# One exponent instead of two for every second band triplet of the attention

### What is the reference?

```python
scores = jnp.einsum('bhqd,bhkd->bhqk', q, k)
bias = compute_bias(rel_bias_table, s, s)[None]
scores = scores + bias
attn = jax.nn.softmax(scores.astype(jnp.float32), axis=-1).astype(scores.dtype)
out = jnp.einsum('bhqk,bhkd->bhqd', attn, v)
```

### Which lines change?

A band triplet whose number n in the order of triplets is odd keeps its two exponents. One whose n is even gets a single exponent over all its tiles, and that one waits for VectorE's addition to the band tile.

```diff
                     if is_left:
                         scalar.activation(dst[:, :, 0:qw], src[:, :, 0:qw], AF.Exp,
                                           bias=far[:, h:h + 1]).then_inc(expd.h, expd.up())
-                    elif has_band:
+                    elif has_band and n % 2:
                         if k > 1:
                             scalar.activation(dst[:, 1:k, 0:qw], src[:, 1:k, 0:qw], AF.Exp)
                         scalar.wait_ge(bandd.h, bandd.at(bands[n + 1]))
                         scalar.activation(dst[:, 0, 0:qw], src[:, 0, 0:qw], AF.Exp
                                           ).then_inc(expd.h, expd.up())
                     else:
+                        if has_band:
+                            scalar.wait_ge(bandd.h, bandd.at(bands[n + 1]))
                         scalar.activation(dst[:, :, 0:qw], src[:, :, 0:qw], AF.Exp
                                           ).then_inc(expd.h, expd.up())
```

### What did one profiled run look like?

The page is one execution under the profiler, slowest core; times in us unless marked ns, Lnnn a source line. Parts: engine busy times, 40 slices in busy tenths (PEclk is TensorE's granted clock), DMA queues, the critical chain, the costliest instruction groups (busy, mean ns, idle before and its releaser), DMA issues. The chain is left out here.

```text
span 3318.2 us, 53684 instructions; the slowest of 8 cores (3305.2 to 3318.2 us)
## 1 busy us (share of the span) xinstructions
PE 2852.7 (86%) x14456; PEld 1169.8 (35%) x14456; DVE 2139.4 (64%) x3281; ACT 2324.9 (70%) x3215; POOL 618.1 (19%) x827
## 2 busy tenths in 40 slices
PE   0457999999997995899899999999999765799998
PEld 0143434344343442344322222222222234444443
DVE  5789998998996962223044444444454437999893
ACT  3787776766765642344499999999999605777672
POOL 0013443443442300001000000000000002344220
PEclk9989999999998997999899999999999888999999
DMA  7700112112110114433211211211111251111101
GB/s 233 206 20 26 45 39 71 45 39 61 55 39 33 41 62 147 157 104 91 70 25 24 48 24 25 48 24 31 42 25 25 70 197 33 33 46 39 58 27 64
DMA packets 81442, 206.72 MB, mean 62 GB/s; under 512 B 11385, under 2 KB 23801, under 8 KB 79100
## 3 DMA queue, kind: packets, MB, share of 16 engines
q1 hardware_dynamic: 79992, 203.07, 20.6%
q10 hardware_dynamic: 1156, 0.22, 0.0%
HBM read 157.10 MB, written 46.14 MB: 61 GB/s over the span
## 5 line engine op out<-in xcount | busy, mean ns | idle before, releaser
L1392 PE MATMUL p3av<-p3et,p3vx 128*128 128x410 bf16 (+1 forms) x2560 | 601.8, 342 | 0.5 <-ACT p3et L1426 0.5
L667 PE MATMUL f1psA<-T,f1big 128*128 128x512 fp8e4 x2048 | 490.5, 381 | 9.0 <-ACT f1big L881 7.3
L1373 PE MATMUL p3sc<-p3qd,p3kd 64*128 64x410 bf16 (+1 forms) x2560 | 433.5, 337 | 38.9 <-DMA p3qd<-qscr 13.8
L1424 ACT ACTIVATE p3et<-p3sc 128x820 bf16<-128x820 f32 (+1 forms) x432 | 395.7, 916 | 2.0 <-issue 0.3
L872 ACT ACTIVATE f1cv<-f1H,cbsb,cwsb 128x512 f32<-128x512 f32 x256 | 207.8, 812 | 250.4 <-DVE f1H L561 240.7
L1353 DVE TENSOR_TENSOR p3sc<-p3sc,p3strip 128x410 f32<-128x410 f32 (+17 forms) x432 | 201.9, 467 | 278.3 <-PE p3sc L1373 277.6
L1331 DVE RECIPROCAL p3rr<-p3av 64x410 f32<-64x410 f32 (+1 forms) x80 | 217.5, 2718 | 226.2 <-PE p3av L1392 226.2
L931 POOL COPY f1small<-f1H 128x2 f32<-128x2 f32 x224 | 237.8, 1062 | 630.0 <-DVE f1H L561 430.7
L1429 ACT ACTIVATE p3et<-p3sc 128x1230 bf16<-128x1230 f32 (+3 forms) x288 | 316.1, 1226 | 2.1 <-PE p3sc L1373 1.7
L1392 PEld LDWEIGHTS p3av<-p3et,p3vx 128*128 128x128 bf16 x2560 | 179.6, 98 | 345.4 <-issue 284.8
L667 PEld LDWEIGHTS f1psA<-T,f1big 128*128 128x128 f16 x2048 | 191.7, 97 | 259.2 <-issue 47.5
(11 more groups left out here) (172 smaller groups left out, 4371.5 us busy)
## 6 DMA issues: line engine op xcount, KB each, us to landing
f1big<-w SPq DMA_DIRECT2D x64, 512.0 KB, 10.2
f1big<-x SPq DMA_DIRECT2D x64, 256.0 KB, 4.2
x1s<-f1big SPq DMA_DIRECT2D x64, 256.0 KB, 4.0
p2in<-x1s SPq DMA_DIRECT2D x32, 512.0 KB, 4.6
p3kd<-kscr SPq DMA_DIRECT2D x32, 512.0 KB, 7.3
f1xin<-x SPq DMA_DIRECT2D x27, 512.0 KB
p3qd<-qscr SPq DMA_DIRECT2D x32, 256.1 KB, 7.9
kscr<-p2st SPq DMA_DIRECT2D x64, 128.0 KB, 2.3
```

Of the source, the lines that this page charges most:

```text
L667: ins = tensor.matmul(ps, yq[:, 512 * c + 128 * k:512 * c + 128 * (k + 1)], T2[:, 1024 * c + 512 * h:1024 * c + 512 * (h + 1)], start=Fals ...
L1373: ins = tensor.matmul(sc[n % 2][:, 512 * i:512 * i + qw], kd[s][p:p + 64, 128 * kt:128 * (kt + 1)], qd[s][p:p + 64, q0:q0 + qw], start=Tru ...
L1392: ins = tensor.matmul(av[b % 2][:, 0:qw], vx[h % 2][:, 128 * kt:128 * (kt + 1)], et[n % 3][:, QW * i:QW * i + qw], start=(t == 0 and i == ...
L1424: scalar.activation(dst[:, 1:k, 0:qw], src[:, 1:k, 0:qw], AF.Exp)
```

### How fast was the old version?

| | |
|---|---|
| median of three executions | 3317.52 us (3316.76 to 3324.7) |
| the profiled execution, its own time | 3319.73 us |
| its span, slowest core | 3318.2 us |
| spans of the eight cores | 3305.2 to 3318.2 us |
| mean granted TensorE clock, by core | 0.961 to 0.965 |
| TensorE busy over the span | 2852.7 us (86%) |
| ScalarE busy | 2324.9 us (70%) |
| VectorE busy | 2139.4 us (64%) |

### Did it help?

Change in run time: +0.87%.

| | before | after |
|---|---|---|
| executions compared | 3316.76, 3317.52, 3321.88, 3324.7 us | 3347.67, 3350.28 us |
| ratio, 95% interval | | 1.0087 [1.0062, 1.0111] |
| span of the profiled execution, slowest core | 3318.2 us | 3346.1 us |
| spans of the eight cores | 3305.2 to 3318.2 us | 3327.0 to 3346.1 us |
| attention, first to last start of a score matmul, by core | 982.3 to 983.5 us | 1009.4 to 1010.9 us |

The change makes the kernel slower, by some 29 us.

A forecast was written before the change was run, and what follows sets the result against it. The prediction took ScalarE to set the pace in the attention. 216 even band triplets losing 0.09 us each, 19 us in all, gave 3336 us, 8 times in 10 between 3317 and 3350; slower by over 0.3% had 0.65.

The forecast's parts named there:

- ScalarE sets the pace of the attention, TensorE waits for nothing else, and an exponent less is worth 0.06 us: Attention: scores start about 0.14 us after an exponent ends; one instruction less saves some 0.06 us, 13 us over half the band triplets.
- The wait comes to bear only on wide additions and costs 0.2 us at full width: Even band triplets: single exponent starts behind VectorE's addition, losing 0.2 us for a 0.59 us addition, about nothing for 0.39 us.
- The loss isn't won back: Behind each even band triplet: the next even one's scores start only when this exponent has ended, so its addition is later too.
- An even triplet loses 0.09 us on average, 19 us in sum: Even band triplets: with a mean addition of 0.467 us each loses about 0.09 us, 19 us over 216.
- The other side, an exponent that starts at once and runs at 1.09 us, so that the time ends at 3305 us: Even band triplets, counter-case: wide ones lose nothing, narrow ones gain, up to 13 us in all, ending at 3305 us.

### Why was the prediction right in its direction and short in its size?

The main cause of the measured outcome: a single exponent over all tiles of a band triplet can't start before VectorE has added the bias to the band tile, and for wide additions that is later than ScalarE comes free. The loss is 27 us in the attention, which went from 983 to 1010 us on every core. It is shown from both sides. With the same single exponents but additions of 14 columns, 0.18 us instead of up to 0.59, the attention took 973 us, 10 less than before. With two exponents kept and only the wait put ahead of both, it took 1024 us, 41 more than before.

The prediction was 3336 us in a range of 3317 to 3350; the changed kernel took 3347.67 and 3350.28, the upper end of that range, and the ratio to before is 1.0087 [1.0062, 1.0111]. The loss was forecast at 19 us and is 27 in the attention. Point by point (an even triplet is one that got the single exponent; in two of the five blocks of a head the last triplet ahead of the band has only two tiles):

- *ScalarE sets the pace of the attention, TensorE waits for nothing else, and an exponent less is worth 0.06 us.* Right but for one place, behind the two-tile triplets (below). Where the addition is short enough a merged triplet takes 1.09 us instead of 1.15, 64 times in the changed kernel and nearly everywhere with the additions cut. The Trainium skill, Perfetto Trace Analysis, "Optimizing Scalar/DVE Operations", puts the engine-busy overhead of one more ScalarE instruction on PSUM at about 51 ns; the traces are near it, with 0.06 us.
- *The wait comes to bear only on wide additions and costs 0.2 us at full width.* Right in mechanism, and for the later triplets of a block nearly in size: those of 398 to 410 columns went from 1.15 to 1.30 or 1.31 us, 0.16 more. The circle from one even exponent's end to the next one's is 0.14 us to the scores, 0.44 to the addition, the addition, 0.10 to the exponent, and 1.20 of exponent: 1.88 us and the addition. With 0.59 that is 2.47, and 2.46 is what a pair of triplets takes (1.15 and 1.31). The exponent in between covers the rest.
- *The loss isn't won back.* Right. The odd triplets kept their 1.15 us and the other triplets theirs; nothing behind the band became shorter.
- *An even triplet loses 0.09 us on average, 19 us in sum.* This term was too small. It took every even triplet to stand behind one of 1.15 us, and every addition to start 0.44 us behind the scores, as with the one that it read, the second of its block. The measured mean is 0.127 us, 27.4 us over 216. (Its rule, a loss of the addition's length less 0.39 us and a gain of at most 0.06, summed over the additions of the trace, gives 21 us.) The difference sits at the head of the blocks, the first one or two band triplets of each. There the exponent ahead is one of right tiles that takes 1.09 us, or a triplet of two tiles, 1.07, or the one after it, 0.99, and so covers less of the same circle; and the first addition starts 0.51 us behind the scores. 2.54 us of circle less 1.09 is 1.45, less 1.07 is 1.47, and 2.47 less 0.99 is 1.48: the medians measured. The 40 first ones lost 0.38 us each, 15.2 us in all, where the prediction's rule gave them 8; with these alone split again the attention fell from 1010 to 995 us. The 16 even ones that come second behind a two-tile triplet lost 5.4 us, where the rule gave them 3. For the 160 others, those it had in view, the rule gave 10 us and the loss was 7, of which 1.8 come from additions that VectorE starts late (by up to 0.35 us; there are nine of these in the whole attention, as in the kernel before, and together they cost 2.4 of the 27 us).
- *The other side, an exponent that starts at once and runs at 1.09 us, so that the time ends at 3305 us.* It did not happen. With the additions cut to 14 columns the attention does run nearly so, at 973 us; six cores then had spans of 3289 to 3302 us, and the slowest core, at a lower clock, 3325.7.

The extra 0.07 us of the first addition of a block come from a second wait, for a strip that is long ready. With that wait kept in one block of five, the addition started at 0.44 us and the triplet cost 1.38 instead of 1.45 us.

That the first band triplet behind a two-tile triplet took as little as 0.99 us in the kernel before is TensorE's doing. The two-tile exponent and what follows it there, core 0:

```profile
2019.37 1.03 ACT L1429 ACTIVATE p3et<-p3sc 128x820 bf16<-128x820 f32 x1
...
2019.80 0.50 PE L1373 MATMUL p3sc<-p3qd,p3kd 64*128 64x410 bf16 x3
...
2020.23 0.70 PE L1392 MATMUL p3av<-p3et,p3vx 128*128 128x410 bf16 x3
...
2020.45 0.85 ACT L1424 ACTIVATE p3et<-p3sc 128x820 bf16<-128x820 f32 x1
...
2020.87 0.52 PE L1373 MATMUL p3sc<-p3qd,p3kd 64*128 64x410 bf16 x3
2021.20 0.51 ACT L1426 ACTIVATE p3et<-p3sc 128x410 bf16<-128x410 f32 x1
...
2021.86 0.50 PE L1373 MATMUL p3sc<-p3qd,p3kd 64*128 64x410 bf16 x3
```

The short exponent ends at 2020.40, but the next scores start only at 2020.87, 0.47 us later and not 0.14, with TensorE at work in between: in the order of the program it has the three matmuls of a weighing to do first. So the two-tile triplet seems to take 1.07 us. The band triplet's scores started at 2019.80, its first exponent 0.65 us later at 2020.45, and the scores behind it 0.15 us after its second exponent's end at 2021.71. From 2019.80 to 2021.86 that is 2.06 us for the two triplets together, and 0.99 is what 1.07 leaves of it, not the time that ScalarE needs. In all 32 such places of the attention the two medians are 0.47 and 2.06 us.

What stays open is what makes nine additions late, and what slowed some pairs of cores ahead of the attention in the variants.

### What carries over to other kernels?

Splitting an instruction so that one part needs no late input is worth its fixed cost when that input comes later than the engine comes free, and merging is right where it comes earlier: here the single exponent won 0.06 us with additions of up to 0.37 us, broke even near 0.43 us in the middle of a block, and lost up to 0.48 us. That speaks for splitting by the length of what is waited for and not by parity; no run here did so. With two buffers in turn, sum the whole circle (release, refill, addition, exponent) and take from it what the instruction in between really takes at that place. One steady stretch is no sample of the heads of the blocks, which carried over half of the loss here.

### What did the runs show of the hardware?

- A wait that has long been satisfied isn't free: the strip's wait put VectorE's first addition at 0.51 us behind the scores instead of 0.44. The Trainium skill, Perfetto Trace Analysis, "Per-instruction lifecycle: what the profiler-reported window actually captures", has the profiler's window begin only behind the semaphore wait; the trace agrees in that the 0.07 us lie ahead of the addition's record, which stays at 0.59 us.
- The length of a ScalarE record is no measure of its pace. The left tiles' exponents of 1230 columns had shorter records after the change, 1321 ns in the mean instead of 1435, and their triplets took 1.17 us in both. The groups by shape, first before, then after:

```profile
L1419 ACT ACTIVATE p3et<-p3sc,p3far 128x1230 bf16<-128x1230 f32 x48 | 64.7, 1435 | 0.0
```

```profile
L1419 ACT ACTIVATE p3et<-p3sc,p3far 128x1230 bf16<-128x1230 f32 x48 | 61.0, 1321 | 0.0
```

- An exponent with a bias from an SBUF column took 1.17 us per triplet against 1.09 without one, at the same size; no run isolates the bias from the place of these triplets.
- ScalarE's list of waits shows 22.8 us of idle time after the change, while the waiting cost 41 us with the instructions unchanged. An instruction that must wait also loses the overlap with the record ahead of it, 0.11 us here (an exponent that waited for nothing started at 2039.44, with 2039.55 for the end of the one ahead), and no view counts that as waiting.
- Nine of the 432 band additions started up to 0.35 us late on VectorE, at the same triplets on all eight cores, before the change and after it; they cost nothing while the exponent was split and 2.4 us when it waited for them. The cause is not shown.
